# B and Wi in two transfers of 64 rows, and the two folded weights in column halves, in a recurrent block on one core

**Trace summary.** How to read it: one execution, slowest core, us unless ns; L and a number is a source line. 1 busy time by engine, 2 the same in 40 slices (tenths; PEclk the granted TensorE clock), 3 DMA queues, 4 the chain that set the end, 5 groups by cost and what they waited for, 6 DMA issues and landing times.

```text
span 291.1 us, 20738 instructions
## 1 busy us (share of the span) xinstructions
PE 260.9 (90%) x8618; PEld 127.5 (44%) x8618; DVE 185.9 (64%) x844; ACT 109.5 (38%) x615; POOL 14.5 (5%) x54
## 2 busy tenths in 40 slices
PE   8889989999989999989999999999999999999994
PEld 4344444444444444444444444444444444444464
DVE  2356666666667666667666667666666666667545
ACT  2333333433333433333433333433333433333432
POOL 3000000000000000000000000000000000000012
PEclk9999999999999999999999999999999999999999
DMA  2310000230000000000000000000000000000000
GB/s 75 101 41 6 15 11 11 78 158 0 9 9 9 9 9 0 9 9 9 9 9 0 9 9 9 9 9 0 9 9 9 9 9 0 9 9 9 11 14 20
DMA packets 6355, 5.44 MB, mean 19 GB/s; under 512 B 705, under 2 KB 5954, under 8 KB 6210
## 3 DMA queue, kind: packets, MB, share of 16 engines
q1 hardware_dynamic: 5906, 4.98, 5.5%
q10 hardware_dynamic: 432, 0.20, 0.3%
HBM read 3.08 MB, written 2.10 MB: 18 GB/s over the span
## 4 chain that ended last, share of the span: by engine, by line
PE 59%; ACT 28%; issue 11%; DVE 1%; POOL 0%; POOLq 0%; DVEq 0%
ACT h L326 28%; PE pre_odd L381 26%; PE pre_even L381 26%; PE gate_ps L381 5%; PE warm_ps L381 1%; PE up_ps L381 0%; PE down_ps L381 0%; PE mix_even L411 0%; POOL root L298 0%; POOLq L57 0%; PE mix_even L381 0%; PE up_ps L418 0%; PE pre_odd L418 0%; DVE both_late L913 0%; DVE gate_late L908 0%
## 5 line engine op out<-in xcount | busy, mean ns | idle before, releaser
L326 ACT ACTIVATE h<-pre_odd 128x8 f32<-128x8 f32 x260 | 46.1, 177 | 87.9 <-PE pre_odd L381 87.9
L381 PE MATMUL pre_odd<-h,wc 128*32 128x8 f32 x2080 | 64.6, 186 | 13.1 <-ACT h L326 0.2
L326 ACT ACTIVATE h<-pre_even 128x8 f32<-128x8 f32 x251 | 44.5, 177 | 84.8 <-PE pre_even L381 84.8
L381 PEld LDWEIGHTS pre_odd<-h,wc 128*32 128x32 f32 x2080 | 41.0, 108 | 79.1 <-ACT h L326 76.9
L381 PE MATMUL pre_even<-h,wc 128*32 128x8 f32 x2008 | 62.4, 187 | 12.6
L381 PEld LDWEIGHTS pre_even<-h,wc 128*32 128x32 f32 x2008 | 39.5, 108 | 77.7 <-ACT h L326 76.1
L381 PE MATMUL up_ps<-x_T,wgu 128*32 128x128 f32 x744 | 37.7, 274 | 0.0
L381 PE MATMUL down_ps<-wd,hid 128*32 128x128 f32 x720 | 36.5, 274 | 0.0
L381 PE MATMUL gate_ps<-x_T,wgu 128*32 128x128 f32 x744 | 29.5, 274 | 0.0
L758 DVE SCALAR_TENSOR_TENSOR gt<-th,gate_ps 128x384 f32<-128x384 f32 x31 | 17.2, 554 | 16.8 <-ACT th L331 16.8
L331 ACT ACTIVATE th<-gate_ps 128x128 f32<-128x128 f32 x93 | 25.3, 272 | 0.0
(11 more groups left out here) (155 smaller groups left out, 262.6 us busy)
## 6 DMA issues: line engine op xcount, KB each, us to landing
out<-y SPq DMA_DIRECT2D x32, 64.0 KB, 1.6
x_sb<-x_t SPq DMA_DIRECT2D x1, 1536.0 KB, 6.6
wgu_int<-w_gate_up SPq DMA_DIRECT2D x1, 384.0 KB, 3.1
x_sb<-x_t SPq DMA_DIRECT2D x1, 256.0 KB, 2.9
wd_int<-w_down SPq DMA_DIRECT2D x1, 192.0 KB, 2.4
wc<-w_chain SPq DMA_DIRECT2D x2, 64.0 KB, 2.3
wo<-w_out SPq DMA_DIRECT2D x1, 128.0 KB
x_sb<-x_t SPq DMA_DIRECT2D x1, 128.0 KB, 2.8
```

The source lines that it names most:

```text
L326: nc.scalar.activation(h[:, parity, i * BATCH:(i + 1) * BATCH], z(k, i, parity), TANH).then_inc(h_ready, 1)
L381: last = nc.tensor.matmul(out[c:c + COLS, :], lhsT[:, c:c + COLS], rhs, start=start, stop=stop, skip_group_check=True)
```

**Starting point.**

| what | before |
|---|---|
| median of 3 runs | 293.06 us |
| profiled execution, its own time | 292.86 us |
| its span in the profile | 291.1 us |
| busy: TensorE, VectorE, ScalarE, GpSimd | 260.9, 185.9, 109.5, 14.5 us |
| granted TensorE clock, mean over the span | 1.00 |
| B and A issued on the SP queue | 0.80 and 1.24 us |
| Wi and Ws issued on the ScalarE queue | 0.79 and 1.23 us |
| weight loads of the warm-up groups of 496 columns | 0.41 us apart |
| eight weight loads of the first product, together | 0.20 us |
| first tanh starts | 4.56 us |
| second to fifth tanh start | 5.11, 5.65, 6.20, 6.75 us |

**Reference program.**

```python
u  = einsum('bsd,nd->bsn', x, Wi) + bi
sp = einsum('bsd,nd->bsn', x, Ws) + bs
def step(state, inp):                       # 512 steps, state is 8 x 128
    u_t, sp_t = inp
    state = tanh(state @ A.T + u_t @ B.T) + sp_t
    return state, state @ C.T
out = einsum('bsn,dn->bsd', ys, Wo) + bo
x = layernorm(x + out)
gate, up = einsum('bsd,hd->bsh', x, wg), einsum('bsd,hd->bsh', x, wu)   # hidden 384
x = layernorm(x + einsum('bsh,dh->bsd', silu(gate) * up, wd))
```

**Change tried.** B and Wi (neighbouring columns of one array) come in two transfers of 64 partitions and 256 columns each, one per queue, where they came in two of 128 partitions and 128 columns. The last warm-up group has 144 columns where it had 288. B Wi and A Ws are each computed as two products of 64 columns into different PSUM banks, with a semaphore count after each. VectorE copies both halves of B Wi and the second half of A Ws; ScalarE copies the first half of A Ws. The product of B Wi with the first 8 columns of x runs its first 64 output rows after the first copy and the rest after the second. The other counts of `products` and `folded` drop by two.

```diff
--- before.py
+++ after.py
@@ -168,9 +168,17 @@
         last_down = warm_ps
 
 
+        def bwi_half(n):
+            return (gate_ps, down_ps)[n][:, 0:D // 2]
+
+        def aws_half(n):
+            return (up_ps, mix_bank[1])[n][:, 0:D // 2]
+
         bwi_loaded, aws_loaded, wo_loaded, ffn_loaded = sem("bwi_loaded"), sem("aws_loaded"), sem("wo_loaded"), sem("ffn_loaded")
         x_loaded = [sem(f"x_loaded{i}") for i in range(len(X_CHUNKS))]
         consts_ready = sem("consts_ready")
+        bwi_product, aws_product = sem("bwi_product"), sem("aws_product")
+        bwi_folded, aws_folded = sem("bwi_folded"), sem("aws_folded")
         products = sem("products")
         folded = sem("folded")
         centred = sem("centred")
@@ -203,7 +211,8 @@
 
         @block.sync
         def _(sp):
-            sp.dma_start(wc[:, D:2 * D], w_chain[:, D:2 * D]).then_inc(bwi_loaded, 16)
+
+            sp.dma_start(wc[0:D // 2, D:3 * D], w_chain[0:D // 2, D:3 * D]).then_inc(bwi_loaded, 16)
             sp.dma_start(wc[:, 0:D], w_chain[:, 0:D]).then_inc(aws_loaded, 16)
             sp.wait_ge(bwi_loaded, 32)
             sp.wait_ge(aws_loaded, 32)
@@ -316,10 +325,13 @@
         @block.scalar
         def _(act):
             a, b = X_CHUNKS[0]
-            act.dma_start(wc[:, 2 * D:3 * D], w_chain[:, 2 * D:3 * D]).then_inc(bwi_loaded, 16)
+            act.dma_start(wc[D // 2:D, D:3 * D], w_chain[D // 2:D, D:3 * D]).then_inc(bwi_loaded, 16)
             act.dma_start(wc[:, 3 * D:4 * D + 2], w_chain[:, 3 * D:4 * D + 2]).then_inc(aws_loaded, 16)
             act.dma_start(x_sb[:, a:b], x_t[:, a:b]).then_inc(x_loaded[0], 16)
             nc.scalar.preload_act_table(TANH)
+
+            act.wait_ge(aws_product, 1)
+            nc.scalar.activation(AWs_T[:, 0:D // 2], aws_half(0), COPY).then_inc(aws_folded, 1)
 
             def chain_tanh(k, i, parity):
                 act.wait_ge(z_ready, k * STEPS + i + 1)
@@ -496,23 +508,29 @@
                     if i == 15:
                         mix_x(parity)
 
-            for columns in (496, 496, 496, 496, 496, 288):
+            for columns in (496, 496, 496, 496, 496, 144):
                 keep_warm(columns)
 
 
+            half = [slice(0, D // 2), slice(D // 2, D)]
             pe.wait_ge(bwi_loaded, 32)
-            mm(gate_ps[:, 0:D], Wi, B_T, start=True, stop=True).then_inc(products, 1)
+            for n in range(2):
+                mm(bwi_half(n), Wi, B_T[:, half[n]], start=True, stop=True).then_inc(bwi_product, 1)
             pe.wait_ge(aws_loaded, 32)
-            mm(up_ps[:, 0:D], Ws, A_T, start=True, stop=True).then_inc(products, 1)
+            for n in range(2):
+                mm(aws_half(n), Ws, A_T[:, half[n]], start=True, stop=True).then_inc(aws_product, 1)
 
             mm(z(0, 0, 0), B_T, bi_head[:, 0:BATCH], start=True, stop=False)
-            pe.wait_ge(folded, 1)
             pe.wait_ge(x_loaded[0], 16)
-            mm(z(0, 0, 0), BWi_T, x_sb[:, 0:BATCH], start=False, stop=True).then_inc(z_ready, 1)
+            for n in range(2):
+                pe.wait_ge(bwi_folded, n + 1)
+                last = mm_rows(z(0, 0, 0), BWi_T, x_sb[:, 0:BATCH], (n + 1) * D // 2, start=False, stop=True,
+                               first=n * D // 2)
+            last.then_inc(z_ready, 1)
             mm(pre[1][:, BATCH:HEAD], BWi_T, x_sb[:, BATCH:HEAD], start=True, stop=False)
             mm(pre[1][:, BATCH:HEAD], B_T, bi_head, start=False, stop=False)
             mm(pre[1][:, BATCH:HEAD], A_T, bs_head, start=False, stop=False)
-            pe.wait_ge(folded, 2)
+            pe.wait_ge(aws_folded, 2)
             mm(pre[1][:, BATCH:HEAD], AWs_T, x_sb[:, 0:HEAD - BATCH], start=False, stop=True)
 
             for i in range(1, STEPS):
...
@@ -775,11 +793,13 @@
                     dve.wait_ge(y_stored[parity], stored * 16)
                 ln_out(y[:, parity, :], v, 1, root, y_ready)
 
+            for n in range(2):
+                dve.wait_ge(bwi_product, n + 1)
+                nc.vector.tensor_copy(BWi_T[:, n * D // 2:(n + 1) * D // 2], bwi_half(n)).then_inc(bwi_folded, 1)
+
+            dve.wait_ge(aws_product, 2)
+            nc.vector.tensor_copy(AWs_T[:, D // 2:D], aws_half(1)).then_inc(aws_folded, 1)
             dve.wait_ge(products, 1)
-            nc.vector.tensor_copy(BWi_T, gate_ps[:, 0:D]).then_inc(folded, 1)
-            dve.wait_ge(products, 2)
-            nc.vector.tensor_copy(AWs_T, up_ps[:, 0:D]).then_inc(folded, 1)
-            dve.wait_ge(products, 3)
             z_copied = signal(nc.vector.tensor_copy(z_col[:], down_ps[:, 0:1]))
             dve.wait_ge(consts_ready, 12)
             dve.wait_ge(dve_step, z_copied)
...
```

More of the change, by code:

```diff
@@ L530, in _ @@
                 if i == 4:
-                    pe.wait_ge(folded, 3)
+                    pe.wait_ge(folded, 1)
                     mm(pre[0][:, HEAD:BLK], ident[:], z_wide[:, HEAD:BLK], start=False, stop=True)
@@ L542, in _ @@
                 if i == 11:
-                    pe.wait_ge(folded, 4)
+                    pe.wait_ge(folded, 2)
                     mm(up_ps[:, 0:D], Ws, WoC_T[:], start=True, stop=True).then_inc(products, 1)
@@ L548, in _ @@
                 if i == 14:
-                    pe.wait_ge(folded, 6)
+                    pe.wait_ge(folded, 4)
                     mix_bias(0)
@@ L802, in _ @@
             bo_centred = signal(without_mean(bo_sb[:], bo_sum[:], bo_at))
-            dve.wait_ge(products, 4)
+            dve.wait_ge(products, 2)
             nc.vector.tensor_copy(WoC_T[:], gate_ps[:, 0:D]).then_inc(folded, 1)
-            dve.wait_ge(products, 5)
+            dve.wait_ge(products, 3)
             nc.vector.scalar_tensor_tensor(out=mix_x_T[:], in0=ident[:], scalar=-1.0 / D,
                                            in1=up_ps[:, 0:D], op0=ALU.add, op1=ALU.add).then_inc(folded, 1)
-            dve.wait_ge(products, 6)
+            dve.wait_ge(products, 4)
             dve.wait_ge(dve_step, bo_centred)
```

**Outcome.** Change in run time: +0.19%.

The changed kernel took 293.56 us (median of 12 executions, 293.13 to 294.25) against 293.06 us (292.88 to 293.21). The ratio is 1.0019, with a 95% interval of 1.0012 to 1.0026: 0.5 us slower.

What follows compares the result with a forecast made beforehand. The 512 recurrence steps (chain 59% TensorE, 28% ScalarE) were taken to set the end, the diff acting once, at start-up: 0.07 - 0.03 + 0.03 + 0.1, less the cap, gives 0.13 us gained, so 292.93 us, range 292.65 to 293.20.

Steps and rivals of the forecast that it cites:

- The step that failed: Start-up transfers: 1 KB rows guessed to land B and Wi 0.1 us earlier, and A and Ws queued behind as much.
- The 2.3 us to landing: Start-up: the time the old transfers of 512-byte rows took to land, from which 0.1 us less was guessed.
- The sum: Start-up gain: 0.07 - 0.03 + 0.03 + 0.1, less what the cap takes, given as 0.13 us.
- TensorE's order as a cap: Start-up: if A and Ws don't land sooner, TensorE's order caps the gain near 0.03 us.
- The halved copies: VectorE's start-up copies: 64 columns should take 0.22 us against 0.29 for 128, so the path loses 0.07 us.
- The way to slower that was named: Shorter warm-up idles TensorE, clock rises later, some seven steps slow: 0.6 us, 293.7 us; slower by over 0.2%: chance 0.06.
- 0.07 - 0.03 = 0.04 us: Start-up: 0.07 us gained by the shorter last copy, 0.03 us taken back for reloading weights in each product's second half.
- The 0.03 us expected from running the last product in two parts: Start-up: the last product with x runs on half of its rows after the last copy, 0.03 us gained.

**Why the prediction was wrong.**

The kernel was forecast to gain 0.13 us, to 292.93 us, and took 293.56 us, 0.5 us more than before. **The main cause** of the 0.5 us is the two transfers of 64 partitions. Put alone into the old kernel, on another chip, they made it 0.13% slower (293.66 against 293.33 us, interval 0.04 to 0.22%, that is 0.1 to 0.6 us), and its trace has the same late arrivals; with everything else of the change and the old transfers the kernel took 293.11 us against the same 293.33 us, not distinguishable from it. Whether the difference between 0.33 and 0.5 us is noise or the work of another part of the change is not shown. The first transfer of 64 partitions on each queue was issued in 0.55 and 0.58 us where one of 128 took 0.39 and 0.41 us. The first data moved 0.3 us later, B and Wi reached TensorE 0.22 us later and A and Ws 0.57 us later. The first tanh starts 0.87 us after the latter where it was 1.00 us, as before the change the product of A Ws still queued behind that of B Wi when its weights were there. So 0.57 - 0.13 is the 0.44 us by which the first tanh is late, and in the two traces compared the 512 steps carry that to the end.

Which step of the transfer makes A and Ws that late is open. Ws was issued in 0.83 us instead of 0.46 us and landed last. But with the new transfers alone, where Ws was issued just as slowly (0.84 us), it landed at about 3.5 us and A, issued in 0.56 us, came last at about 4.12 us. The long issue of Ws by itself is therefore not what holds TensorE.

**The step that failed** was the guess that two transfers with 1 KB rows would land 0.1 us earlier than two with 512-byte rows, and pull A and Ws with them. In its place the runs showed B and Wi 0.22 us and A and Ws 0.57 us later. The guess went by the length of the rows and left out the issue. The 2.3 us to landing that it started from belong to the SP queue's two transfers, B and A; Wi, on the ScalarE queue, took 2.0 us. The rows to judge the issue by lay in the trace of before: every start-up transfer was issued in 0.33 to 0.46 us, from 0.5 to 128 KB, and none had 64 partitions, so nothing supported a price for that shape. The sum had a second flaw: its terms make 0.17 us, and the 0.04 us taken off for the cap were not worked out. Two kernels part row length from partition count: four transfers of 64 partitions with 512-byte rows were still issued in 0.55 us and more each (294.50 us in all), one transfer of 128 partitions with 1 KB rows in 0.39 us. Taking even and odd partitions instead of lower and upper half left 0.55 and 0.57 us.

The Trainium skill, page "DMA: Bandwidth & Descriptors", section "Rules for kernel authors", advises against two transfers to disjoint halves of the partitions, since both share the same DMA engines, and for a single transfer of 128 partitions. The runs agree that the halves bring nothing, and show a cost that the rule doesn't name; the single transfer itself measured the same as before (ratio 1.000). The Trainium skill, page "Perfetto Trace Analysis", section "DMA Instruction — HWDGE (DVE, Sync)", says that the record of an issue covers waiting for the descriptor generator as well as its work. The 0.83 us of the unchanged Ws transfer could be such a wait; no run here parts the two.

**TensorE's order as a cap** was the right mechanism, used the wrong way round. The prediction said that a gain would be capped if A and Ws didn't land sooner. Since their product is computed ahead of the product with x, their lateness also costs, here 0.44 of 0.57 us: the copies of B Wi were done at 4.30 us, and their user started at 4.62 us. With the transfers of B and Wi untouched and Ws alone issued one place later, TensorE was again held until 4.09 us and the kernel took 293.31 against 293.11 us, with an interval of the ratio from 1.000 to 1.002. That is weak evidence by the time alone; the chain of waits, which runs through that landing, carries it.

**The halved copies** were sized right, 0.23 us against the estimated 0.22, and ScalarE's copy ended at 4.86 us, ahead of the first tanh at 5.00. Copies and products together were expected to gain 0.07 - 0.03 = 0.04 us, and from the arrival of B and Wi to the end of the last copy of B Wi the changed kernel took 0.95 us (0.96 us with the old transfers) where the unchanged products took 1.01 us, in the kernel before and with the transfers alone. In the changed kernel that had no use, as TensorE was waiting for A and Ws. The 0.03 us expected from running the last product in two parts were not measured by themselves.

**The way to slower that was named**, a clock that rises later because the warm-up is shorter, didn't come about. TensorE did sit idle longer before the weights (0.72 us against 0.51), but the eight weight loads at 4.62 us took 0.15 us, and those at the same place before, 4.20 us, took 0.20; the steps were 0.54 to 0.55 us apart from the start in both. With the full warm-up kept and only the new transfers put in, the kernel was still slower than before (293.66 against 293.33 us), so the loss doesn't need the shorter warm-up. Slower first steps do occur elsewhere: where B and Wi came in four transfers of 64 partitions, the first five steps were 0.59 to 0.64 us apart and cost 0.3 us.

**What to carry to other kernels.**

Price the issue of a transfer by its own row in the profile, and by its shape: here halving the partitions and doubling the row length lengthened the issue by 0.16 us, and the weights behind it came 0.57 us later where its own came 0.22 us later. Here 128 partitions were the better shape for the first weights, in two transfers as well as in one. When a program waits in order for several inputs, follow the one that lands last, even if the change only touches the first: shortening the work behind an input gains nothing while the engine stands at the next one.

**What the runs showed that was not expected.**

- A transfer of 64 partitions is slower to issue than one of 128, at 1 KB and at 512 bytes a row, contiguous or interleaved: 0.55 to 0.58 us against 0.39 to 0.41 us for the first one on a queue. Fewer partitions are not slower in general, as the output bias, one partition and 0.5 KB, was issued in 0.33 us, though later and alone. The transfer behind a 64-partition one took 0.83 or 0.84 us on the ScalarE queue in all four kernels with such transfers, whether it had 128 partitions or 64, against 0.56 or 0.57 us on the SP queue. Why is open.
- TensorE's rate in the start-up isn't the same in every trace, though the granted clock reads 1.00 in all stretches looked at. The 128-column matmuls of A Ws took 422 ns before (at 3.56 us) and 422 ns with the transfers alone (at 4.16 us), but 272 to 297 ns with Ws issued later (at 4.09 us). The warm-up groups, 0.41 us for 496 columns, are 0.83 ns a column, which is the lower level of 1.2 GHz; the quicker products are near those of the loop (274 ns). When it rose isn't tied to one part of the change by these runs. It moves the first tanh by some 0.2 us: the tanh came 0.65 us after A and Ws with Ws issued later, and 0.90 us after them with the transfers alone.
- Executions of the changed kernel are spread over 1.1 us, those of the kernel before over 0.3 us. With the transfers put back the spread was as wide (292.29 to 293.60), while with the transfers alone ten of eleven executions lay within 0.43 us. That points to the halved products and copies or the shorter warm-up rather than to the transfers; which of them and why stays open.
- The loop, which no kernel here changes, doesn't keep its length in every trace. Against the trace of the kernel before, the delay went from 0.49 us at the first tanh to 0.80 us at the last with the transfers alone, from 0.28 to 0.63 us with one transfer of 128 partitions and 1 KB rows, and from 0.02 to -0.55 us with the old transfers and everything else changed; with Ws issued after x it stayed at 0.18 us. In the first two a single step at the start of a block lost 0.16 to 0.17 us of it. The cause is open, and one trace for each kernel cannot tell its variation from an effect of the kernel. Times of the start-up, read from one trace each, therefore agree with the medians only to a few tenths of a us.
